# Moving the per-expert input and output biases of a routed feed-forward layer into its matmuls, and two shared tiles of the last layer to the front

**Profile.** The page is one execution under the profiler, slowest core; times in us unless marked ns, Lnnn a source line. Parts: engine busy times, 40 slices in busy tenths (PEclk is TensorE's granted clock), DMA queues, the critical chain, the costliest instruction groups (busy, mean ns, idle before and its releaser), DMA issues.

```text
span 713.9 us, 13439 instructions
## 1 busy us (share of the span) xinstructions
PE 653.3 (92%) x5067; PEld 477.2 (67%) x5067; DVE 469.0 (66%) x1000; ACT 343.7 (48%) x566; POOL 244.7 (34%) x221
## 2 busy tenths in 40 slices
PE   5999888998999998899989999789999988889996
PEld 4656546666666675786787555566676757678884
DVE  6688777678785655855545788787756558634444
ACT  4367643225655555013522686646656552234442
POOL 4000011002437437217640000124676476147731
PEclk9999999999999999969999899999999999889998
DMA  8300000015020302012256000000203020211112
GB/s 332 162 1 2 1 1 1 0 31 221 1 61 1 91 9 52 1 35 47 37 227 297 1 1 2 1 1 1 62 1 90 14 49 1 64 35 41 41 28 91
DMA packets 12818, 38.13 MB, mean 53 GB/s; under 512 B 2163, under 2 KB 8666, under 8 KB 11220
## 3 DMA queue, kind: packets, MB, share of 16 engines
q1 hardware_dynamic: 9268, 32.64, 13.6%
q0 software_dynamic: 2432, 4.11, 2.8%
q10 hardware_dynamic: 1056, 0.52, 0.2%
HBM read 33.47 MB, written 4.71 MB: 53 GB/s over the span
## 4 chain that ended last, share of the span: by engine, by line
PE 68%; DVE 17%; issue 5%; ACT 5%; POOL 3%; DMA 2%; DVEq 0%; ACTq 0%; POOLq 0%; SPq 0%
PE banks L972 6%; PE banks L960 5%; PE banks L537 4%; PE banks L479 4%; PE banks L215 4%; PE banks L2073 3%; PE banks L216 3%; PE banks L217 3%; PE banks L1009 3%; PE banks L309 2%; DVE work L764 2%; PE banks L1458 2%; PE banks L454 2%; PE banks L2063 2%; PE banks L496 2%
## 5 line engine op out<-in xcount | busy, mean ns | idle before, releaser
L1155 POOL TENSOR_TENSOR work<-work 128x512 f32<-128x512 f32 x64 | 85.5, 1343 | 97.9 <-ACT work L1117 97.9
L764 DVE TENSOR_REDUCE work<-banks 128x2 f32<-128x512 f32 x128 | 84.6, 688 | 26.4 <-PE banks L479 18.8
L304 POOL TENSOR_TENSOR ln_rstd<-ln_var_eps,minus_half_and_newton 128x4 f32<-128x4 f32 x16 | 17.7, 1104 | 170.0 <-DVE ln_var_eps L270 161.3
L972 PE MATMUL banks<-work 128*64 128x256 f32 x512 | 64.1, 388 | 4.0 <-ACT work L1117 3.5
L960 PEld LDWEIGHTS banks<-work_split 64*128 64x128 f32 x768 | 47.7, 186 | 12.6 <-issue 7.2
L972 PEld LDWEIGHTS banks<-work 128*64 128x64 f32 x512 | 32.8, 136 | 32.4 <-ACT work L1117 16.3
L960 PE MATMUL banks<-work_split 64*128 64x256 f32 x768 | 54.2, 287 | 0.2
L1215 DVE TENSOR_TENSOR work_split<-banks,work_split 128x512 fp32r<-128x512 f32 x32 | 22.0, 686 | 44.1 <-ACT work_split L1097 44.0
L1117 ACT ACTIVATE work<-work,small_operands 128x1024 f32<-128x1024 f32 x32 | 36.8, 1150 | 28.6 <-DVE work L1227 28.1
L309 PE MATMUL banks<-small_operands 128*128 128x128 f32 x354 | 47.2, 294 | 3.3 <-DVE ln_var_eps L270 3.3
L309 PEld LDWEIGHTS banks<-small_operands 128*128 128x128 f32 x354 | 45.4, 209 | 5.3 <-DVE ln_var_eps L270 4.1
(11 more groups left out here) (373 smaller groups left out, 1595.5 us busy)
## 6 DMA issues: line engine op xcount, KB each, us to landing
raw_b<-in_wf SPq DMA_DIRECT2D x1, 6528.0 KB, 23.7
raw_a<-in_wf SPq DMA_DIRECT2D x1, 4096.0 KB, 12.8
raw_b<-reciprocal_rows SPq DMA_DIRECT2D x6, 512.0 KB, 5.7
raw_a<-reciprocal_rows SPq DMA_DIRECT2D x6, 512.0 KB, 5.5
raw_a<-in_wf SPq DMA_DIRECT2D x1, 2048.0 KB, 14.2
raw_b<-in_wb SPq DMA_DIRECT2D x1, 2048.0 KB, 18.3
raw_a<-in_wb SPq DMA_DIRECT2D x1, 2048.0 KB, 8.1
small_operands<-in_small SPq DMA_DIRECT2D x1, 1386.0 KB, 10.1
```

Of the source, the lines that this page charges most:

```text
L764: nc.vector.tensor_reduce(a_nm[:, t:t + 2, j], bank(7 - n % 2).rearrange("p (e k) -> p e k", e=2), AX.X, ALU.max, negate=True).then_inc(A[ ...
L972: last = nc.tensor.matmul(ps[DH * h:DH * (h + 1), 4, (b % 2) * S:(b % 2 + 1) * S], w_v[:, 2 * b + kb, (2 * p + h) * DH:(2 * p + h + 1) * D ...
L1155: nc.gpsimd.tensor_tensor(w_ps[g % 2].rearrange("p (h q) -> p h q", h=2), v[:, :, 0, :], v[:, :, 1, :], ALU.add).then_inc(W["ps"].sem, 1)
```

**Old kernel.**

| | before |
| --- | --- |
| median of 3 runs | 715.72 us |
| the profiled execution: own time, span | 715.72 us, 713.9 us |
| TensorE matmul busy | 653.3 us (92%) |
| VectorE busy | 469.0 us (66%) |
| ScalarE busy | 343.7 us (48%) |
| GpSimd busy | 244.7 us (34%) |
| `L1_ffn`, from its first transposes to the reloaded rows | 301 to 367 us |
| granted TensorE clock, 303 to 311 us, 311 to 317, 317 to 361 | 0.50, 0.59, 1.00 |
| `L3_ffn`, from its first transposes to the end | 604 to 714 us |

**Task.**

```python
def _L1_ffn_ref(x, centroids, gamma, beta, W1, b1, W2, b2):
    def _sublayer(xs, g, b, W1e, b1e, W2e, b2e):
        mu = jnp.mean(xs, axis=-1, keepdims=True)
        var = jnp.mean(jnp.square(xs - mu), axis=-1, keepdims=True)
        h = (xs - mu) * jax.lax.rsqrt(var + EPS) * g + b
        return xs + jax.nn.relu(h @ W1e.T + b1e) @ W2e.T + b2e
    feats = x.reshape(-1, x.shape[-1])
    scores = feats @ centroids.T
    expert = jnp.argmax(scores, axis=1)
    onehot = jax.nn.one_hot(expert, E)
    alpha = jax.nn.sigmoid(jnp.sum(feats * centroids[expert], axis=-1, keepdims=True))
    ys = jax.vmap(_sublayer, in_axes=(None, 0, 0, 0, 0, 0, 0))(feats, gamma, beta, W1, b1, W2, b2)
    y = jnp.einsum('te,etd->td', onehot, ys)
    return alpha * y + (1.0 - alpha) * feats

def _L3_ffn_ref(x, ...):
    ...                                   # top 2 of 8 experts, silu(g) * u
    y = jnp.einsum('end,ne->nd', eo, combine)
    shared = jax.nn.silu(xt @ sh_gate) * (xt @ sh_up) @ sh_down
    return (y + shared).reshape(b, s, d)
```

**Change tried.** The shift by `beta` is multiplied by the first matrix beforehand (`f1_shifts_pe`: 32 products, 12 of them within the last pass of the attention ahead, 20 in the norm behind it) and added to `b1` by VectorE. `b2` is added by a product of one row in each tile of `output`, in place of the product for all tokens. The table has five parts for three, and is read 8 values at a time. The counts of `stream` change, and the 32 behind the last `output` go. In the last layer `FRONT` is 4 for 2.

```diff
@@ -56,7 +56,7 @@
     ("den_ones", 4 * BLK), ("gamma", E), ("beta", E), ("b1", 4 * E), ("b2", E),
     ("quant_bias", P), ("ln_l_w", 1), ("ln_l_b", 1), ("ln_c_w", 1), ("ln_c_b", 1), ("bo", P),
     ("centroids", E), ("gate_w", E), ("router_w2", E), ("b_experts", P), ("W_Q", P), ("W_K", P), ("W_inv", P),
-    ("router_w1", P), ("W_O", P), ("wo0", P), ("quant_w", P), ("lora_a", P), ("lora_b", P), ("b2blocks", NT * D),
+    ("router_w1", P), ("W_O", P), ("wo0", P), ("quant_w", P), ("lora_a", P), ("lora_b", P), ("b2rows", E * D),
 ):
     SMALL[_name] = (N_SMALL, _width)
     N_SMALL += _width
@@ -310,7 +310,8 @@
         def norm_pe(pe, n, m, src=xn, k=6):
             if n == 3:
-                stream(18, 4)
+                f1_shifts_pe(pe, range(3, 8))
+                stream(3, 4)
             elif n in (2, 6):
                 for h in range(2):
@@ -1053,6 +1054,8 @@
                 pair(x + 1)
                 next_scores(x + 1)
                 denominators(x + 1)
+                if c == 0:
+                    f1_shifts_pe(pe, range(0, 3))
                 pair(x + 2)
                 next_scores(x + 2)
                 denominators(x + 2)
@@ -1622,12 +1624,12 @@
             k = j % AHEAD
             eng.wait_ge(s_slot[k], 16 * (j // AHEAD + 1 + (len(range(k, TILES1, AHEAD)) if c else 0)))
-        def find(tables, j, tiles, engine, groups, span=8):
-
-
-            if j % span:
+        def find(tables, j, tiles, engine, groups):
+
+
+            if j % 8:
                 return
-            n = min(span, tiles - j)
+            n = min(8, tiles - j)
             for k, (at, most) in groups.items():
                 _, values = nc.values_load_multi_w_load_instructions(
                     tab_t[0:1, at + j:at + j + n], engines=[engine], min_val=0, max_val=most,
@@ -1635,8 +1637,8 @@
                 for i in range(n):
                     tables[j + i, k] = values[i]
-        def of_expert(tables, j, name):
-            return sm[:, bass.ds(tables[j, "one"] + SMALL[name][0], 1)]
+        def gamma_at(tables, j):
+            return sm[:, bass.ds(tables[j, "gamma"] + SMALL["gamma"][0], 1)]
         def rank_products(pe, c):
@@ -1663,8 +1665,23 @@
                                                excl.unsqueeze(2).to_broadcast((P, E, NT)), ALU.add))
             return rank
-        def f1_variance(dve):
+        def f1_shifts_pe(pe, experts):
+
+            pe.wait_ge(ld["f1"], 16)
+            for e in experts:
+                for f in range(NF):
+                    last = nc.tensor.matmul(ps[:, 5, S + e * NF + f:S + e * NF + f + 1],
+                                            raw_a[:, e * W_F1 + f * P:e * W_F1 + (f + 1) * P], col("beta", e, 1),
+                                            start=False, stop=True, skip_group_check=True)
+            last.then_inc(s_gb, 1)
+
+        def f1_shifts_dve(dve, order):
+
+            dve.wait_ge(s_gb, 2)
+            b1 = col("b1")
+            nc.vector.tensor_tensor(b1, b1, ps[:, 5, S:S + E * NF], ALU.add).then_inc(s_gd, 1)
             nc.vector.tensor_scalar(n_v2, Z[0].mv[:, :, 1], 1.0 + EPS, EPS * EPS, ALU.mult, ALU.add).then_inc(s_v2, 1)
+            order.done(nc.vector.memset(n_ec[:, 0:1], -63.5))
         def f1_pe(pe, m):
             def at(name, n):
@@ -1678,6 +1695,8 @@
                 nc.tensor.transpose(ps[:, 7, 0:P], slots1[:, j, 0:D], ident).then_inc(M["xs"].sem, 1)
             def up(j):
+                find(where, j, TILES1, mybir.EngineType.PE, {
+                    "raw": (0, (E - 1) * W_F1), "b2": (2 * TABLE1, (E - 1) * D)})
                 at("af", j - 1)
                 at("xl", j + 1)
                 nc.tensor.matmul(bank(j % 2), n_x[j % 2], raw_a[:, bass.ds(where[j, "raw"], 512)], start=True, stop=True)\
@@ -1694,28 +1713,23 @@
                 at("at", j + 1)
                 at("y", j - 1)
                 o = ps[:, 6 - j % 2, 0:D]
+                nc.tensor.matmul(o, const("ones")[0:1, :], sm[0:1, bass.ds(where[j, "b2"] + SMALL["b2rows"][0], D)],
+                                 start=True, stop=False)
                 for f in range(NF):
                     last = nc.tensor.matmul(o, n_at[j % 2][:, f * P:(f + 1) * P],
-                                            raw_a[:, bass.ds(where[j, "raw"] + (512 + f * P), P)], start=f == 0, stop=f == NF - 1)
+                                            raw_a[:, bass.ds(where[j, "raw"] + (512 + f * P), P)], start=False, stop=f == NF - 1)
                 last.then_inc(M["o"].sem, 1)
             logits_pe(xf, col("centroids"), 5, ready=2 * m + 1)
-            stream(5, 4)
+            stream(8, 4)
             rank_products(pe, 0)
-            stream(14, 4)
+            stream(16, 4)
             pe.wait_ge(s_spots, 1)
             for t in range(NT):
                 last = nc.tensor.matmul(ps[:, 7, 256:256 + TABLE1], n_spot[:, t, :], n_b[:, t, :], start=t == 0, stop=t == NT - 1)
             last.then_inc(s_who, 1)
-            pe.wait_ge(s_hw, 1)
-            nc.tensor.transpose(ps[0:E * NT, 2, 0:P], n_hw, ident).then_inc(s_ht, 1)
-            pe.wait_ge(s_tab, 3)
-            find(where, 0, TILES1, mybir.EngineType.PE, {"raw": (0, (E - 1) * W_F1)}, TILES1)
-            pe.wait_ge(s_hs, 1)
-            for h in range(2):
-                nc.tensor.matmul(bank(2 + h), n_hs, col("b2blocks", h * HALF, HALF)[0:E * NT, :], start=True, stop=True).then_inc(s_b2, 1)
-            pe.wait_ge(ld["f1"], 16)
             stream(8, 4)
+            pe.wait_ge(s_tab, 5)
             slot_back(0)
             slot_back(1)
             up(0)
@@ -1728,7 +1742,6 @@
                 if j:
                     output(j - 1)
             output(TILES1 - 1)
-            stream(32, 4)
         def f1_act(act):
             def at(name, n):
@@ -1737,7 +1750,7 @@
             where = {}
             def hidden(j):
-                find(where, j, TILES1, mybir.EngineType.Activation, {"b1": (TABLE1, (E - 1) * NF)}, TILES1)
+                find(where, j, TILES1, mybir.EngineType.Activation, {"b1": (3 * TABLE1, (E - 1) * NF)})
                 at("tr", j + 1)
                 at("o", j - 1)
                 for f in range(NF):
@@ -1750,9 +1763,8 @@
                 nc.scalar.activation(rows1[:, t, 0:D], xn[:, t, :], ACT.Copy, scale=n_t2[:, t:t + 1]).then_inc(s_row2, 1)
             act.wait_ge(s_lx, 2)
             nc.scalar.activation(n_ex, mcol, ACT.Exp, scale=-1.0).then_inc(s_le, 1)
-            act.wait_ge(s_ht, 1)
-            nc.scalar.activation(n_hs, ps[0:E * NT, 2, 0:P], ACT.Copy).then_inc(s_hs, 1)
-            act.wait_ge(s_tab, 3)
+            act.wait_ge(s_gd, 1)
+            act.wait_ge(s_tab, 5)
             for j in range(TILES1):
                 hidden(j)
@@ -1762,9 +1774,9 @@
             nc.gpsimd.tensor_tensor(n_r2, n_v2, small_cols[:, 0:1].to_broadcast((P, NT)), ALU.pow).then_inc(s_r2, 1)
             pool.wait_ge(s_index, 1)
             nc.gpsimd.tensor_copy(rows1[:, :, D + 1].bitcast(I32), idx_t[:, 0:NT]).then_inc(s_index, 1)
+            pool.wait_ge(s_got, 1)
+            pool.wait_ge(s_rows, 16)
             pool.wait_ge(s_blanked, 32)
-            pool.wait_ge(s_rows, 16)
-            pool.wait_ge(s_got, 1)
             def fetch(j):
                 nc.gpsimd.indirect_dma_start(
@@ -1847,33 +1859,19 @@
                 order.step(nc.vector.tensor_tensor(n_le, n_in.unsqueeze(1).to_broadcast((P, TABLE1, E)),
                                                    across(const("tile_at")[:, 0:TABLE1]), ALU.is_le))
                 order.step(nc.vector.tensor_reduce(n_te, n_le, AX.X, ALU.add))
-                for k, width in enumerate((W_F1, NF, 1)):
+                for k, width in enumerate((W_F1, 512, D, NF, 1)):
                     nc.vector.tensor_scalar(tab_t[:, k * TABLE1:(k + 1) * TABLE1], n_te, float(E - 1), float(width),
                                             ALU.min, ALU.mult).then_inc(s_tab, 1)
-
-            def weighted():
-                dve.wait_ge(s_wrow, 1)
-                nc.vector.tensor_tensor(n_hw.rearrange("p (e t) -> p e t", e=E), hot_et.rearrange("p (e t) -> p e t", e=E),
-                                        rows1[:, :, D].unsqueeze(1).to_broadcast((P, E, NT)), ALU.mult).then_inc(s_hw, 1)
-
-            def biases():
-                for h in range(2):
-                    dve.wait_ge(s_b2, h + 1)
-                    r = res[:, 4 * h:4 * h + 4, :].rearrange("p t d -> p (t d)")
-                    order.done(nc.vector.scalar_tensor_tensor(out=r, in0=bank(2 + h), scalar=gate[:, 3:4], in1=r,
-                                                              op0=ALU.mult, op1=ALU.add))
-                order.wait()
             def who():
                 dve.wait_ge(s_who, 1)
                 nc.vector.tensor_copy(who_t[:, 0:TABLE1], ps[:, 7, 256:256 + TABLE1]).then_inc(s_got, 1)
             def slot(j):
-                find(where, j, TILES1, mybir.EngineType.DVE, {"one": (2 * TABLE1, E - 1)}, TILES1)
```

(27 more changed lines are left out.)

**Predicted.** The first routed layer was taken as bound by a serial chain of TensorE, VectorE and GpSimd fetches, then by TensorE alone, 2.30 us a tile; 1.0 + 1.0 + 1.3 + 3.3 + 3 + 1 = 10.6 us gave about 726 us, between 717 and 734.

**After the run.** Change in run time: +3.1%.

The changed kernel took 737.38 us (median of 4 runs, 732.9 to 738.41) against 715.12 us before (4 runs, 711.2 to 722.12): 1.0307 times as long, 95% interval 1.025 to 1.0365. It is 22 us slower; 726 us was forecast, between 717 and 734. All 21 launches of the changed kernel on record lie between 730.5 and 742.2 us, with a median of 736.4.

The account below looks back on a forecast made before the run.

Parts of the forecast that it names:

- The bias product: In each of the 15 tiles: four 128-column products take 0.89 us, so one more in each adds 3.3 us.
- The table reads: Behind the second slot's transpose: TensorE reads sixteen table values; fifteen took VectorE 1.79 us; 1.3 us added.
- The shift products: In the attention before the first routed layer: twelve products (2.6 us) enter TensorE's queue about 1.3 us early; 1.0 us charged.
- The idle-matmuls: Ahead of the row search: three extra cost 1.4 us at clock 0.50, two more follow; half is recovered: 1.0 us.
- The removal of the bias product for all tokens and of its two residual additions: Before the second slot: they leave the chain, but the slot arrives by DMA only at 323.19, so almost nothing gained.
- The clock after the tiles: Without the 32 idle-matmuls TensorE idles some 8 us, so the clock should halve in the next attention: 3 us.
- The shared tiles: Last layer: two tiles moved to the front save 3.0 us but delay the first expert tile about 4: net 1 slower.

**Why the prediction was wrong.**

The main cause of the 22 us is the bias product that was put into each of the 15 tiles with one row for its contraction: about 9 of them. With the same product on 128 rows and all else as changed the kernel took 728.38 us instead of 737.38. With the one-row product as the only one of the change's four costly parts it took 727.09 us against 716.95 before; there, on 128 rows, 720.9. The second cause is the reading of the address table in the midst of the tiles (731.75 us when read ahead). The third is the two shared tiles in front of the last layer (734.44 us with them back at the end), the fourth the 32 products for the input shift (736.18 us without them). These last two gains lie within the scatter of the changed kernel's launches (730.5 to 742.2 us); the traces show them, as 4.4 and 3.3 us. Together the four give back 9.0 + 5.6 + 2.9 + 1.2 = 18.7 us, which leads to 718.7 us; the kernel that takes back all four measured 720.9.

Point by point:

- **The bias product, forecast at 3.3 us: this is the step that failed most.** I said that four 128-column products take 0.89 us, so one more takes 0.22. The one more had one row, and I priced it by its 128-row neighbours, with no row that shows a change of rows between them. It took 0.41 us and held up the passes behind it by 0.20: 0.61 us a tile, up to 9.1 us in all. On 128 rows it took just the 0.22 us, a tile 2.52 us instead of 2.91.
- **The table reads, forecast at 1.3 us: the second step that failed.** The gap ahead of the first tile's product was about that: TensorE transposed the second slot at 327.23 us and started the product at 328.83, 1.6 us later, against 0.14 before. But I counted one read; the table is read 8 values at a time, so there was a second one at the ninth tile. It stopped TensorE for 1.4 us and the clock fell to its lower level (0.60 granted in the 8.5 us from 352.5). That cost 4.9 us. Reading ahead shortened the 15 tiles from 54.0 to 48.2 us.
- **The shift products, forecast at 1.0 us in the attention and nothing in the norm:** 3.3 us. The twelve took 2.77 us in front of the attention's last passes. In the one kernel where the clock stayed up, this delayed the last softmax sum by 1.1 us, as forecast. In the changed kernel and two others the clock fell to 0.50 behind these one-column products, though TensorE was never idle, and the delay was 2.4 to 2.7 us: the sixteen passes behind them took 2.81 us instead of 1.96. I had no term for that. The twenty in the norm took 4.92 us and ended after VectorE's statistics.
- **The idle-matmuls (products of the identity that nobody reads) ahead of the row search, forecast at 1.0 us:** 0.9 us, from the second variance to the row numbers (18.4 against 17.5 us). Right.
- **The removal of the bias product for all tokens and of its two residual additions, forecast at nothing:** right for the chain. From the row numbers to the first slot's transpose it took 4.4 us in both; the fetch of the rows ends last. But that work had kept TensorE busy. Now TensorE stood idle for 2.6 us there and the clock was at 0.50 from 326 to 332.5 us, where it had been 1.00. The first two tiles' products took 2.07 and 1.59 us in the chain, where a plain one takes 0.86. I hadn't forecast that. No run puts the removed work back, so that it alone had held the clock isn't shown.
- **The clock after the tiles, forecast at 3 us:** without the 32 idle-matmuls behind the tiles the clock did fall, but earlier than I said: it was 0.61 in the norm (386 to 396 us) and 1.00 again in the attention behind it. From the first addition of the reloaded rows to that attention's first product it took 9.6 us for 8.5: 1.2 us.
- **The shared tiles, forecast at 1 us:** 2.9 us by the launches, 4.4 in the traces. The front delayed the expert tiles by 5.7 us (I said 4) and the tail gave back 2.2 (I said 3.0), since the reload of the rows behind them took 3.65 us for 2.81.
- **The attention between the two routed layers** took 2.5 us less than before. The execution before had two slow stretches there, near 395 and 442 us, that the other had not. This hides part of the loss in the pair of profiles.

Most errors went one way, and so the time left the range. Small products were taken at the price of their plain neighbours, and in three places (behind the one-column products, at the first tiles, at the second table read) the clock was taken as full where it fell. The way of the change was right, slower; I gave a slowdown of over 2% a chance of 20%, and it came.

**What to carry to other kernels.**

Price a small matmul by its shape beside its neighbours' and not by its columns: where a one-row product stands between 128-row products, pad it with zero rows (here 0.61 us became 0.22). Read address tables ahead of the loop on TensorE, as a stop of 1.4 us in the midst cost 4.9 us with what the clock took. Work that seems to fill waits has to be laid against the first operand that arrives, not the last: twelve products laid into a wait delayed the chain by 1.1 us at full clock. And look at the granted clock around what was put in or taken out: it fell behind one-column products that kept TensorE busy, and in a wait whose filling work was gone.

**What the runs showed of the hardware.**

- A change from 128 rows to one and back cost TensorE about 0.2 us each way at full clock, while a one-row weight load itself lasts as long as a full one (0.184 against 0.190 us a piece).
- A stop of TensorE for 1.4 us at the ninth tile was followed by the lower clock in the three kernels with one-row products and this read (4.9 us lost). In the one with 128 rows the stop was 1.9 us and the clock stayed at 1.00 (2.2 us lost). So the length of the stop alone doesn't decide; what does stays open.
- Behind 24 passes of one column each, in which TensorE was busy for all of 2.8 us, the granted clock fell to 0.50 in three kernels of four. In the four kernels without these passes it was 1.00 throughout that stretch.
- The same shared tile in front of the last layer took 1.72 or 0.87 us for its first product, as the clock was down or up. From the rank products to the end that kernel took 107.3 or 102.4 us.
